# Half of the scores leave PSUM through ScalarE and are masked by GpSimd; one exponential becomes two

**Trace summary.** How to read it: one execution, slowest core, us unless ns; L and a number is a source line. 1 busy time by engine, 2 the same in 40 slices (tenths; PEclk the granted TensorE clock), 3 DMA queues, 4 the chain that set the end, 5 groups by cost and what they waited for, 6 DMA issues and landing times.

```text
span 927.3 us, 37281 instructions
## 1 busy us (share of the span) xinstructions
PE 692.6 (75%) x16816; PEld 528.3 (57%) x16816; DVE 819.0 (88%) x1619; ACT 457.1 (49%) x629; POOL 439.1 (47%) x577
## 2 busy tenths in 40 slices
PE   2357877887887769776987769777988598634688
PEld 2345656665666547564665556665666466523656
DVE  5668988999999999999997989999999999997422
ACT  2175646546563648353844547274736384610242
POOL 3000143584449445845655444934574565564600
PEclk9988997999799979998888979996999999955579
DMA  6022301210112002110221002200311020010001
GB/s 206 0 71 97 100 1 49 89 45 23 49 54 74 30 4 98 51 51 5 73 77 49 6 26 76 74 31 3 98 52 48 7 75 22 3 33 3 5 2 46
DMA packets 19087, 44.20 MB, mean 48 GB/s; under 512 B 3072, under 2 KB 9360, under 8 KB 18800
## 3 DMA queue, kind: packets, MB, share of 16 engines
q1 hardware_dynamic: 18928, 41.82, 13.7%
HBM read 39.13 MB, written 2.49 MB: 45 GB/s over the span
## 4 chain that ended last, share of the span: by engine, by line
DVE 47%; PE 31%; issue 10%; ACT 4%; POOL 2%; DMA 0%; POOLq 0%; DVEq 0%; ACTq 0%
PE ps L444 13%; DVE rec_t L1175 8%; DVE ZS L1179 8%; DVE ps L1217 8%; PE ps L544 6%; DVE AB L1217 5%; PE ps L460 3%; DVE raw L1217 3%; DVE E L1258 3%; POOL C L1008 2%; DVE rt L1194 2%; DVE AB L1125 2%; PE ps L746 2%; PE ps L735 1%; DVE E L1217 1%
## 5 line engine op out<-in xcount | busy, mean ns | idle before, releaser
L444 PE MATMUL ps<-V,w_ring 128*128 128x256 f32 x1024 | 268.7, 412 | 37.5 <-ACT raw L832 21.7
L444 PEld LDWEIGHTS ps<-V,w_ring 128*128 128x128 f32 x1024 | 198.8, 203 | 82.7 <-issue 29.7
L1179 DVE TENSOR_TENSOR ZS<-ZS,rec_t 128x128 f32<-128x128 f32 x512 | 152.1, 336 | 0.0
L1175 DVE TENSOR_TENSOR rec_t<-AB,ZS 128x128 f32<-128x128 f32 x512 | 150.5, 333 | 0.3
L544 PE MATMUL ps<-C,raw 32*32 32x32 f32 x8192 | 98.1, 203 | 55.0 <-issue 44.3
L544 PEld LDWEIGHTS ps<-C,raw 32*32 32x32 f32 x8192 | 88.2, 115 | 78.0 <-issue 77.6
L822 ACT ACTIVATE sq<-ps 128x512 f32<-128x512 f32 x128 | 76.1, 598 | 108.0 <-PE ps L444 107.4
L1008 POOL TENSOR_TENSOR C<-AB,raw 128x1024 f32<-128x1024 f32 x32 | 75.5, 2387 | 71.3 <-DVE AB L1217 71.3
L997 POOL TENSOR_TENSOR raw<-AB,E 128x1024 f32<-128x1024 f32 x16 | 38.1, 2381 | 107.3 <-DVE AB L1217 107.3
L888 ACT ACTIVATE vb<-hist 32x512 f32<-32x512 f32 x64 | 40.2, 628 | 92.4 <-PE ps L567 48.6
L1050 POOL TENSOR_TENSOR st_all<-st_all,across 128x128 f32<-128x128 f32 x112 | 82.8, 759 | 4.4
(11 more groups left out here) (163 smaller groups left out, 1340.4 us busy)
## 6 DMA issues: line engine op xcount, KB each, us to landing
w_ring<-in_w_bc SPq DMA_DIRECT2D x64, 512.0 KB, 3.3
x_scratch<-raw SPq DMA_DIRECT2D x1, 1024.0 KB, 3.9
xt<-in_x SPq DMA_DIRECT2D x8, 128.0 KB, 2.1
out_y<-C SPq DMA_DIRECT2D x4, 256.0 KB, 2.2
x<-x_scratch SPq DMA_DIRECT2D x7, 128.0 KB, 3.4
coef<-in_sel SPq DMA_DIRECT2D x1, 512.0 KB, 4.7
w_conv<-in_conv_w SPq DMA_DIRECT2D x1, 512.0 KB, 4.1
w_ring<-in_w SPq DMA_DIRECT2D x2, 256.0 KB, 3.1
```

Of the source, the lines that this page charges most:

```text
L444: mm = pe.matmul(ps[:, 6 + u % 2, TB * i:TB * i + TB], weights[:, half, P * g4:P * g4 + P], V[:, half, :], start=(half == 0), stop=(half = ...
L1175: dve.tensor_tensor(rec_t[:, gh], m, two_ways(ZS, *src, r), ALU.mult).then_inc(rec_m, 1)
L1179: dve.tensor_tensor(two_ways(ZS, *new, r), two_ways(ZS, *old, r), rec_t[:, gh], op).then_inc(rec_a, 1)
```

**Old kernel.**

| what | value |
|---|---|
| median of 3 runs | 924.58 us (923.39 to 926.6) |
| profiled execution | 929.09 us, span 927.3 us |
| VectorE (DVE) busy | 819.0 us, 88% |
| TensorE (PE) busy | 692.6 us, 75% |
| ScalarE (ACT) busy | 457.1 us, 49% |
| GpSimd (POOL) busy | 439.1 us, 47% |
| chain that ended last | DVE 47%, PE 31%, issue 10%, ACT 4%, POOL 2% |

**Task.**

```python
def step(carry, inp):
    z, s = carry
    dtE = dt_t[:, :, None, None]
    S = 1.0 / (1.0 + dt_t[..., None] * k_t[..., None] + (dt_t * dt_t)[..., None] * A)
    z = S[..., None] * (z - dtE * A[None, :, :, None] * s + dtE * (Bz_t[..., None] * u_t[:, :, None, :]))
    s = s + dtE * z + dtE * (Bx_t[..., None] * u_t[:, :, None, :])
    y = jnp.einsum('bhn,bhnd->bhd', Cz_t, z) + jnp.einsum('bhn,bhnd->bhd', Cx_t, s)
    return ((z, s), y)
_, ys = jax.lax.scan(step, init, (...))          # 2048 steps
...
out = x + mixer(layernorm(x)); out = out + ffn(layernorm(out))
```

**Patch.** The two waves of half 0 are copied from PSUM into `GM[0]` by ScalarE (`scores_out`), and GpSimd masks them there in place (`masked`); VectorE keeps the mask of half 1. TensorE's waits for the free bank go to the copies. The exponential is cut by groups into two calls; the first stands right behind the logarithm, the second behind a square, a copy and the second wave's `scores_out`. Both must be done before VectorE and GpSimd use `pi`.

```diff
                 else:
-                    pe.wait_ge(gm_ready, 3 * b + 2)
+                    pe.wait_ge(gm_copied, 2 * b + 2)
...
                 elif part == 2 and gh == 0:
-                    pe.wait_ge(gm_ready, 3 * b + 1)
+                    pe.wait_ge(gm_copied, 2 * b + 1)
...
-            def inverse_products(b):
+            def inverse_products(b, gh):
                 act.wait_ge(ln_ready, b + 1)
                 if not isinstance(b, int) or b:
-                    act.wait_ge(ec, EC * b - EH + 11)
+                    act.wait_ge(ec, EC * b - EC + EH * gh + 11)
                     act.wait_ge(psi_ready, 10 * b)
-                act.activation(pi[:, :, :].rearrange("p l a -> p a l"), d_rows_of, ACT.Exp,
+                a = slice(HG * gh, HG * gh + HG)
+                act.activation(pi[:, :, a].rearrange("p l a -> p a l"), d_rows_of[:, a, :], ACT.Exp,
                                scale=-1.0).then_inc(pi_ready, 1)
...
+            def scores_out(b, wave):
+                act.wait_ge(g_mm, 3 * b + wave + 1)
+                act.activation(GM[0][:, 16 * wave:16 * wave + 16].rearrange("p a l -> p (a l)"), ps[:, 5, :],
+                               ACT.Copy).then_inc(gm_copied, 1)
...
                     copy_out(b + 1, 0, 1)
+                scores_out(b, 0)
                 if after:
                     next_block(b + 1)
+                else:
+                    scores_out(b, 1)

             def next_block(b):
                 products_turned(b)
                 rows_out(b, 0, 2, 3)
                 logarithms(b)
+                inverse_products(b, 0)
                 rows_out(b, 0, 3, 4)
-                inverse_products(b)
+                scores_out(b - 1, 1)
+                inverse_products(b, 1)
                 rows_out(b, 0, 4, 8)
...
+            def masked(b, wave):
+                pool.wait_ge(gm_copied, 2 * b + wave + 1)
+                gm = GM[0][:, 16 * wave:16 * wave + 16]
+                pool.tensor_tensor(gm, gm, causal[:, :].unsqueeze(1).broadcast_to([P, 16, L]), ALU.mult).then_inc(gm_ready, 1)
...
                 added(b, 0)
+                masked(b, 0)
                 sheared(b, 1)
+                masked(b, 1)
                 added(b, 1)
...
-                dve.wait_ge(pi_ready, b + 1)
+                dve.wait_ge(pi_ready, 2 * b + 2)
                 dve.tensor_tensor(bt[:, 1:], pd[:, 1:], pi[:, 1:], ALU.mult).then_inc(newton, 1)
...
                         if after:
                             running_products(b + 1)
-                        mask_scores(b, 0)
...
-                operands(b, 1, after_e=lambda: after_e(1), after_scale=lambda: mask_scores(b, 1))
+                operands(b, 1, after_e=lambda: after_e(1))
```

More of the change, by code:

```diff
@@ L238, in mixer_kernel @@
         gm_ready = sem("gm_ready")
+        gm_copied = sem("gm_copied")
         k_mm = sem("k_mm")
@@ L961, in _ @@
             logarithms(0)
-            inverse_products(0)
+            inverse_products(0, 0)
+            inverse_products(0, 1)
             rows_out(0, 0, 0, 8)
@@ L1057, in links @@
                 pool.wait_ge(rec_a, REC * b + REC)
-                pool.wait_ge(pi_ready, b + 1)
+                pool.wait_ge(pi_ready, 2 * b + 2)
                 pool.wait_ge(newton, 2 * b + 2)
@@ L1258, in turn_b, with mask_scores @@
                     dve.transpose(E[:, comp, gh], raw[:, 1 - comp, gh]).then_inc(et_ready, 1)
[L1260 to L1265, removed]
+            def mask_scores(b):
+                dve.wait_ge(g_mm, 3 * b + 3)
+                scored = psf[:, 3072:4096] if isinstance(b, int) and b + 1 == NB else slot(0)
+                dve.tensor_tensor(GM[1], scored.rearrange("p (a l) -> p a l", l=L),
+                                  causal[:, :].unsqueeze(1).broadcast_to([P, HG, L]), ALU.mult).then_inc(gm_ready, 1)
             def gated(b):
@@ L1367, in after_e @@
                             running_products(b + 1)
-                        mask_scores(b, 0)
                 hooks = {2: lambda b: row_scales(b, 0), 5: turn_values} if before else {11: lambda b: row_scales(b, 0), 12: lambda b: split_first(), 13: turn_values}
                 if before:
-                    hooks[8] = lambda b: mask_scores(b - 1, 2)
+                    hooks[8] = lambda b: mask_scores(b - 1)
                     hooks[15] = lambda b: gated(b - 1)
@@ L1422, in _ @@
             layernorm(0, EARLY, 0, 0)
-            mask_scores(NB - 1, 2)
+            mask_scores(NB - 1)
             copy_turned(0)
```

**Effect.** The edit hardly moved the run time (+0.41%).

The changed kernel takes 929.04 us (median of 20 runs, 926.15 to 930.89) against 924.3 us for the kernel before, run beside it on the same chips. The ratio of the means is 1.0041, 95% interval 1.0027 to 1.0055: slower by about 4 us. The time lies inside the predicted range of 917 to 931, but the prediction's sum came to no change, and its likeliest outcome was a time within 0.3% of before.

A forecast was written before the change was run, and what follows sets the result against it. VectorE was taken to bound the kernel where the change acts, with ScalarE's chain nearly as long beside it. 924.58 us, +3.5 over seven blocks, -3.5 in the last, gave 924 us, range 917 to 931.

The forecast's parts named there:

- the prediction's sum: Whole kernel: 924.58 us before, +3.5 over seven blocks, -3.5 in the last block, rounded to 924.
- its likeliest outcome: Whole kernel: time within 0.3% of before, chance 0.40; faster by over 0.3% had 0.34, slower 0.26.
- GpSimd's masks into its idle stretches: GpSimd: the masks it takes over fall in its idle stretches; no time was added for them.
- The way to the slow side: TensorE's next products, held back by ScalarE's copies, delay the following half's scores: 1.5 us per block, about 934; slower overall 0.26.
- the exponential: Seven blocks with a successor: ScalarE's chain ends 0.7 to 1.2 us later, VectorE starts 0.3 to 0.7 later, about +3.5 us.
- the last block: No exponential there: VectorE sheds waits of 4.75 us and masks of 0.69 and 0.68; 3 to 4 us gained net.
- the scale matmuls to take part of the gain back: Last block: TensorE's scale matmuls, queued behind the scores, take back part of VectorE's gain, leaving 3 to 4 us.

**Why the prediction was wrong.**

**The main cause.** The change makes GpSimd's last two additions of a block late, and they then shut VectorE out of its Newton step, the instruction that corrects the inverses `pi`: it takes 4.34 us instead of 2.40 in each of seven blocks, 13.6 us in all. Moving GpSimd's mask of the second wave behind the first operations of its state chain, so out of the additions' way, and changing nothing else, brought the Newton step from 4.34 us back to 2.39 and the kernel from 0.4% slower than before (929.04 us beside 924.3) to 0.4% faster (923.06 us beside 926.47 for the kernel before). Making those additions late in the kernel before, and changing nothing else, made it 0.6% slower (932.1 us beside 926.47) with the same 4.34 us.

**How the two engines exclude each other.** In a middle block of the changed kernel GpSimd's first addition begins at 360.17; free, such an addition takes 2.38 us, so it ends near 362.5. VectorE's coefficient product begins at 360.92 and ends at 364.70; GpSimd's second addition ends at 366.92; the Newton step, begun at 364.73, ends at 369.07. The ends are 2.2 us apart each time, about one instruction's own length (both VectorE steps take 2.29 us in the first block, with nothing beside them): here the instructions run in turn and not side by side. Instructions of VectorE that read PSUM, or only one tensor, are not touched: the transposes take 2.36 us beside the additions in the kernel before, and of the 64 coefficient instructions that read PSUM and one tensor in SBUF (L1156) each takes 0.465 to 0.483 us, whether GpSimd works beside it or not. The Trainium skill, "SBUF — State Buffer", section "Who interferes with whom", says that a VectorE instruction with two SBUF inputs contends with a GpSimd instruction that reads SBUF. By the section "Terms" of the same page the port pair that the two share is held for the full instruction and the loser blocks fully; the trace agrees, with 4.34 against 2.29 us.

**The step that failed.** The prediction put GpSimd's masks into its idle stretches and priced them at nothing. GpSimd was indeed idle, 6.19 us of it ahead of the second mask, but its queue is in order: the mask waits for ScalarE's copy, which stands behind a logarithm, half an exponential and the next square and copy. So the additions behind it began 4.4 us after VectorE's last pair of operand products had begun (360.17 against 355.80), where in the kernel before it had been 1.4 (354.77 against 353.41). The price was 95.1 - 80.9 = 14.2 us in the coefficients of seven blocks (VectorE's stage from the product with `pi` to the first recursion step), which the sum, 924.58 + 3.5 - 3.5 (it comes to 924.58, written as 924), has no term for. The prediction looked for harm in ScalarE and TensorE and never asked what GpSimd's lateness would run into.

The way to the slow side that the prediction did name, TensorE's products held back by ScalarE so that the next recursion waits, does not show: VectorE's waits inside the recursion fell from 11.4 to 2.6 us. It may lie hidden behind a VectorE that comes later: with the mask moved alone they are 11.8 us, against 4.1 in the kernel before outside the one block with 7.3.

**What was forecast right but mis-sized: the exponential.** ScalarE's added copy was to make VectorE start 0.3 to 0.7 us later per block, 3.5 us in seven blocks. The waits for it grew from 5.1 to 11.6 us, 0.9 per block, so 6.5 us and not 3.5. That did not decide the time. With ScalarE's copy moved behind the exponential those waits fell to 7.7 us and the kernel took 940.75 us, because the mask and the additions came later still. With the mask already out of the way the same move made no difference that the runs can tell (923.41 against 923.06 us).

**What was forecast for the last block alone: the masks' gain came back as another wait.** The masks taken from VectorE, 10.9 us of work and 9.9 us of waiting, were counted only against the exponential and in the last block, and only there did the prediction expect the scale matmuls to take part of the gain back. In the whole kernel nearly all of the waiting came back at once: VectorE's wait for the scale matmuls, which hand it the scales of the operands and stand behind the scores in TensorE's queue, grew from 6.7 to 16.5 us. In the last block the forecast was 3 to 4 us; from its first transposes to the end of its last it took 26.77 us instead of 29.43, 2.66 less.

**Why the loss is 4 us and not 14.** That the time still lies inside the predicted range is luck: two amounts that the prediction did not have nearly cancel in the two profiled executions, 14.2 us lost in the coefficients and 12.3 gained in the recursion. The recursion behind the coefficients became shorter, 277.5 us against 289.8. Of these 12.3 us, 8.8 are waits for TensorE that a later VectorE no longer has. 7.3 of the waits of before stand in one block of that one execution, so the typical share is smaller. The rest is recursion steps that are less stretched by GpSimd: in a block in which neither kernel waits the recursion takes 39.5 us instead of 40.3, and 33 of its 128 steps take over 0.33 us instead of 37, each of them with an instruction of GpSimd beside it. With the mask moved alone the coefficients take 74.9 us instead of 95.1, but the waits inside the recursion are back at 11.8 us, and so only some 7 us of these 20 come through. Why GpSimd's state chain stretches fewer steps where it starts sooner behind the recursion's start (3.3 us after it instead of 5.0) was not tried.

**What stays open.** Whether late additions cost as much in other orders of GpSimd's queue was not tried. With the mask moved alone the kernel is faster than the one before, and the largest gain in its stages is the coefficient product, 2.76 us on average instead of 3.51: it starts when less of the second addition is left beside it. How much of the 0.4% is due to each engine was not taken apart.

**What to carry to other kernels.**

An idle engine with a queue in order is not free room: before an operation is put there, look up what it waits for, and what the operations behind it will then run beside. List which of VectorE's instructions read two tensors from SBUF; in this kernel those took GpSimd's time on top of their own (4.34 us instead of 2.29), and the ones that read PSUM or only one tensor, which were not touched, are where GpSimd's work belongs. When an engine is relieved, follow it to its next wait: here the wait for scores became a wait for the matmuls queued behind them.

**What the runs showed of the hardware.**

By the trace, the exclusion is not only a matter of long instructions. The recursion is 128 short instructions per block, 64 products (L1195) and 64 sums (L1199), all from SBUF. The windows of the changed kernel's trace for L1195 alone give the stretch, its length, VectorE's busy time with the count, the granted clock, the DMA share and GB/s; the first is the recursion of the first block, with 2.1 us of GpSimd's work beside it, the second that of a later block, with 25.0 us:

```profile
79.95:113.72 33.77, 15.33 (x64) 1.00 0.36 123
275.96:315.45 39.49, 19.20 (x64) 0.91 0.17 58
```

The same 64 instructions take 3.9 us more in the later block, and the sums (L1199) 3.7 us more, 19.13 against 15.41. The time is not spread evenly: 33 of the 128 steps of the later block take over 0.33 us, 0.51 on average, and each of these has an instruction of GpSimd beside it; in the first block, where GpSimd does nothing beside the steps, none takes over 0.33. So the state chain on GpSimd, which looks free, stands beside a recursion that is 7.6 us per block longer by its instructions' own time. The rule is again that of the Trainium skill's page "SBUF — State Buffer", section "Who interferes with whom". No run here took the state chain away, so the link is read from the trace and not tested.
